# Experts stage of a four-layer block: steps of 256 rows of one expert, with W1 as the stationary operand of the first product

### What does this kernel compute?

```python
x = x + attention_0(layernorm(x), ctx)
x = x + quantised_mlp(layernorm(x))
x = x + attention_1(layernorm(x), ctx)
x = x + moe(layernorm(x))

def moe(x):
    scores = x @ Wr + br                       # 8 experts
    indicator = one_hot(top_k(scores, 2)).sum(-2)
    weights = softmax(where(indicator > 0, scores, -inf))
    out = 0
    for i in range(8):
        h = relu((x * indicator[i]) @ W1[i] + b1[i])   # 256 -> 1024
        out += (h @ W2[i] + b2[i]) * weights[i]        # 1024 -> 256
    return out
```

### What does the change do?

A step now takes 256 rows of one expert (TR = 256, Q = 2 blocks of 128), and the fixed number of steps is 39, which is 78 blocks of 128 rows where there were 72. In the first product, W1 (128x128) is the stationary operand and turned x (256 columns) the moving one, so that the inner layer comes out turned; the eight transposes of a tile, the copy `take_h` and the f32 copy `xT` are gone. The ReLU reads the product directly and applies the scale. The inner layer's product has one PSUM tile where it had two, the output's has two where it had one. On PE the order of a step is: first product of k+1, turning of x of k+2, second product of k. On VectorE it is: weighing of k-1, the weights' copies, splitting of the inner layer of k+1, low half of x of k+2. Each step makes two indirect adds, one after the other. The padding rows written at the end of each expert's region are 256 instead of 128.

```diff
 WN = D * HID // P
-CAP = T + P
+TR = 2 * P
+CAP = T + TR
 ROW = D + 2
-NTL = (2 * T + E * (P - 1)) // P + 1
-NTL += NTL % 2
+NTL = (2 * T + E * (TR - 1)) // TR
...
-            sp.dma_start(xs[E * CAP:E * CAP + P, :], pad[:, :]).then_inc(padded, 16)
+            for q in range(TR // P):
+                sp.dma_start(xs[E * CAP + q * P:E * CAP + (q + 1) * P, :], pad[:, :]).then_inc(padded, 16)
             sp.wait_ge(cnt_r, 1)
             for e in range(E):
                 n = nc.sync.value_load(cnt[0:1, e:e + 1], min_val=0, max_val=T)
-                sp.dma_start(xs[bass.ds(n + e * CAP, P), :], pad[:, :]).then_inc(padded, 16)
-            sp.wait_ge(padded, 16 * (E + 1))
+                for q in range(TR // P):
+                    sp.dma_start(xs[bass.ds(n + (e * CAP + q * P), P), :], pad[:, :]).then_inc(padded, 16)
...
     with Scope(nc, "ex") as s:
-        row = [s.sb(f"row{j}", [P, ROW]) for j in range(2)]
-        meta = [s.sb(f"meta{j}", [P, 2]) for j in range(2)]
-        mt = [s.sb(f"mt{j}", [P, 2]) for j in range(2)]
-        xT = s.sb("xT", [P, DT, P])
-        xT_hi, xT_lo = ([s.sb(f"xT_{n}{j}", [P, DT, P], F16) for j in range(2)] for n in ("hi", "lo"))
-        h = [s.sb(f"h{j}", [P, HID]) for j in range(2)]
-        hT = s.sb("hT", [P, HT, P])
-        hT_hi, hT_lo = ([s.sb(f"hT_{n}{j}", [P, HT, P], F16) for j in range(2)] for n in ("hi", "lo"))
-        yb = [s.sb(f"yb{j}", [P, D]) for j in range(2)]
-        yo = [s.sb(f"yo{j}", [P, D]) for j in range(2)]
-        b2s = s.sb("b2s", [P, E, D])
-        ps_t = s.ps("ps_t", [P, CH])
-        ps_h = [s.ps(f"ps_h{j}", [P, HID]) for j in range(2)]
-        ps_u = s.ps("ps_u", [P, HT, P])
-        ps_y = s.ps("ps_y", [P, CH])
-        b2_in, t_r, xf_r, xhi_r, xlo_r, h_mm, h_r, u_r, hf_r, hhi_r, hlo_r, y_mm, meta_r, mt_r, yb_r, yo_r, added = (
-            s.sem(n) for n in ("b2_in", "t_r", "xf_r", "xhi_r", "xlo_r", "h_mm", "h_r", "u_r", "hf_r", "hhi_r", "hlo_r",
+        row = [s.sb(f"row{j}", [P, Q, ROW]) for j in range(2)]
+        meta = [s.sb(f"meta{j}", [P, Q, 2]) for j in range(2)]
+        mt = [s.sb(f"mt{j}", [P, Q, 2]) for j in range(2)]
+        xT_hi, xT_lo = ([s.sb(f"xT_{n}{j}", [P, DT, TR], F16) for j in range(2)] for n in ("hi", "lo"))
+        hT = s.sb("hT", [P, HT, TR])
+        hT_hi, hT_lo = ([s.sb(f"hT_{n}{j}", [P, HT, TR], F16) for j in range(2)] for n in ("hi", "lo"))
+        yb = s.sb("yb", [P, Q, D])
+        yo = [s.sb(f"yo{j}", [P, Q, D]) for j in range(2)]
+        b2s = x_res[:, 0:E, :]
+        ps_t = s.ps("ps_t", [P, DT, TR])
+        ps_h = s.ps("ps_h", [P, HT, TR])
+        ps_y = [s.ps(f"ps_y{j}", [P, Q, D]) for j in range(2)]
...
+        def in_pairs(eng, lead, lag, step):
+
+            odd = NTL % 2
+            for k in range(-lead, 4 + odd):
+                step(k, k % 2)
+            with eng.Fori(2, NTL // 2 - 2, 1) as i:
+                for j in range(2):
+                    step(2 * i + (j + odd), (j + odd) % 2)
+            for k in range(NTL - 4, NTL + lag):
+                step(k, k % 2)
...
             def turn_x(i, j):
                 pe.wait_ge(row_in[j], 16 * (i // 2 + 1))
-                need(pe, xf_r, i)
-                need(pe, xhi_r, i)
+                need(pe, xlo_r, i)
                 for d in range(DT):
-                    last = nc.tensor.transpose(ps_t[:, d * P:(d + 1) * P], row[j][:, d * P:(d + 1) * P], ident[:, :])
+                    for q in range(Q):
+                        last = nc.tensor.transpose(ps_t[:, d, q * P:(q + 1) * P], row[j][:, q, d * P:(d + 1) * P], ident[:, :])
                 last.then_inc(t_r, 1)
 
             def up(i, j):
                 e = look_up(nc.tensor, 1, i, E - 1)
-                need(pe, xhi_r, i + 1)
-                need(pe, xlo_r, i + 1)
-                need(pe, h_r, i - 1)
+                pe.wait_ge(xhi_r, i + 1)
+                pe.wait_ge(xlo_r, i + 1)
                 whi, wlo = (x[:, :, :].rearrange("p e n -> p (e n)") for x in w1)
-                parts = [(xT_hi[j], whi), (xT_hi[j], wlo), (xT_lo[j], whi)]
-                for c in range(2):
-                    for n, (d, (a, b)) in enumerate((d, p) for d in range(DT) for p in parts):
-                        last = nc.tensor.matmul(ps_h[j][:, c * CH:(c + 1) * CH], a[:, d, :],
-                                                b[:, bass.ds(e * WN + d * HID + c * CH, CH)],
-                                                start=(n == 0), stop=(n == 3 * DT - 1))
-                last.then_inc(h_mm, 1)
-
-            def turn_h(i, j):
-                need(pe, h_r, i + 1)
                 for g in range(2):
                     need(pe, hf_r, 2 * (i - 1) + g + 1)
                     for n in range(4 * g, 4 * g + 4):
-                        last = nc.tensor.transpose(ps_u[:, n, :], h[j][:, n * P:(n + 1) * P], ident[:, :])
-                    last.then_inc(u_r, 1)
+                        m = 0
+                        for d in range(DT):
+                            for a, b in ((whi, xT_hi[j]), (whi, xT_lo[j]), (wlo, xT_hi[j])):
+                                last = nc.tensor.matmul(ps_h[:, n, :], a[:, bass.ds(e * WN + d * HID + n * P, P)], b[:, d, :],
+                                                        start=(m == 0), stop=(m == 3 * DT - 1))
+                                m += 1
+                    last.then_inc(h_mm, 1)
 
             def down(i, j):
                 e = look_up(nc.tensor, 1, i, E - 1)
-                need(pe, hhi_r, i + 1)
-                need(pe, hlo_r, i + 1)
-                need(pe, yb_r, i)
+                pe.wait_ge(hhi_r, i + 1)
+                pe.wait_ge(hlo_r, i + 1)
+                need(pe, yb_r, i - 1)
                 whi, wlo = (x[:, :, :].rearrange("p e n -> p (e n)") for x in w2)
-                for n in range(HT):
-                    for m, (a, b) in enumerate(((hT_hi[j], whi), (hT_hi[j], wlo), (hT_lo[j], whi))):
-                        last = nc.tensor.matmul(ps_y[:, 0:D], a[:, n, :], b[:, bass.ds(e * WN + n * D, D)],
-                                                start=(n == 0 and m == 0), stop=(n == HT - 1 and m == 2))
+                for q in range(Q):
+                    for n in range(HT):
+                        for m, (a, b) in enumerate(((hT_hi[j], whi), (hT_hi[j], wlo), (hT_lo[j], whi))):
+                            last = nc.tensor.matmul(ps_y[j][:, q, :], a[:, n, q * P:(q + 1) * P],
+                                                    b[:, bass.ds(e * WN + n * D, D)],
+                                                    start=(n == 0 and m == 0), stop=(n == HT - 1 and m == 2))
                 last.then_inc(y_mm, 1)
 
             def step(k, j):
                 if there(k + 1, NTL):
-                    up(k + 1, 1 - j)
+                    up(k + 1, (j + 1) % 2)
                 if there(k + 2, NTL):
                     turn_x(k + 2, j)
                 if there(k, NTL):
-                    turn_h(k, j)
-                if there(k - 1, NTL):
-                    down(k - 1, 1 - j)
-
-            in_steps(nc.tensor, NTL, 2, 1, step)
+                    down(k, j)
+
+            in_pairs(nc.tensor, 2, 0, step)
...
-            def split_x(i, j):
+            def high_x(i, j):
                 act.wait_ge(t_r, i + 1)
-                need(act, xlo_r, i)
-                nc.scalar.mul(xT[:, :, :], flat(ps_t), XN_SCALE).then_inc(xf_r, 1)
-                need(act, h_mm, i - 1)
-                nc.scalar.mul(xT_hi[j][:, :, :], flat(ps_t), XN_SCALE).then_inc(xhi_r, 1)
+                need(act, h_mm, 2 * (i - 1))
+                nc.scalar.mul(xT_hi[j][:, :, :], ps_t[:, :, :], XN_SCALE).then_inc(xhi_r, 1)
 
             def relu(i, j):
                 e = look_up(nc.scalar, 1, i, E - 1)
-                need(act, hlo_r, i)
                 for g in range(2):
-                    act.wait_ge(u_r, 2 * i + g + 1)
+                    act.wait_ge(h_mm, 2 * i + g + 1)
+                    need(act, hlo_r, i)
                     act.sem_inc(turned, 1)
                     for n in range(4 * g, 4 * g + 4):
-                        last = nc.scalar.activation(hT[:, n, :], ps_u[:, n, :], ACT.Relu,
-                                                    bias=b1T[:, bass.ds(e * HT + n, 1)])
+                        last = nc.scalar.activation(hT[:, n, :], ps_h[:, n, :], ACT.Relu,
+                                                    bias=b1T[:, bass.ds(e * HT + n, 1)], scale=unscale[:, 0, bass.ds(e, 1)])
                     last.then_inc(hf_r, 1)
 
             def step(k, j):
+                if there(k + 1, NTL):
+                    relu(k + 1, (j + 1) % 2)
                 if there(k + 2, NTL):
-                    split_x(k + 2, j)
-                if there(k, NTL):
-                    relu(k, j)
-
-            in_steps(nc.scalar, NTL, 2, 0, step)
+                    high_x(k + 2, j)
+
+            in_pairs(nc.scalar, 2, 0, step)
...
-            def take_h(i, j):
-                e = look_up(nc.vector, 1, i, E - 1)
```

(132 more changed lines are left out.)

### Where does the old version spend its time?

How to read it: one execution, slowest core, us unless ns; L and a number is a source line. 1 busy time by engine, 2 the same in 40 slices (tenths; PEclk the granted TensorE clock), 3 DMA queues, 4 the chain that set the end, 5 groups by cost and what they waited for, 6 DMA issues and landing times. The chain is left out here.

```text
span 1794.2 us, 31716 instructions
## 1 busy us (share of the span) xinstructions
PE 1377.9 (77%) x7807; PEld 940.4 (52%) x7808; DVE 1215.4 (68%) x2288; ACT 749.9 (42%) x1530; POOL 503.0 (28%) x419
## 2 busy tenths in 40 slices
PE   5789998269984009849969999534089999999993
PEld 3347776234431008715547777423057777777772
DVE  6847776862699896613657777578557777677772
ACT  0546664023444641100257777345234444444441
POOL 1057775000000000010027777146512222222221
PEclk9889999579998559955689999655589999999997
DMA  5000000100122520040012222377422222222224
GB/s 180 3 1 1 0 0 1 53 0 0 68 108 105 192 89 1 0 131 0 0 27 83 82 82 83 107 246 224 134 57 41 41 41 41 42 42 45 41 41 109
DMA packets 62799, 114.08 MB, mean 64 GB/s; under 512 B 8480, under 2 KB 48768, under 8 KB 62048
## 3 DMA queue, kind: packets, MB, share of 16 engines
q1 hardware_dynamic: 49312, 95.61, 16.5%
q0 software_dynamic: 13440, 17.90, 6.1%
HBM read 77.50 MB, written 40.18 MB: 66 GB/s over the span
## 5 line engine op out<-in xcount | busy, mean ns | idle before, releaser
L1812 POOL DMA_INDIRECT acc<-ex_yo,ex_mt x72 | 111.1, 1543 | 367.1 <-DVE ex_yo L1786 355.8
L549 PE MATMUL at_ps_s<-c_M,at_xnT_hi 128*128 (+1 forms) x512 | 160.9, 397 | 20.3 <-issue 13.3
L571 PE MATMUL at_ps_y<-c_VW,at_pT_hi 128*128 (+1 forms) x1024 | 171.1, 273 | 1.3 <-DVE main_x_res L669 1.3
L1193 PE MATMUL gm_bank<-f_WdT,f_xqT 128*128 128x256 f32 x384 | 87.2, 388 | 106.1 <-DVE f_xqT L1153 104.2
L1732 ACT ACTIVATE ex_hT<-ex_ps_u,e_b1T 128x128 f32<-128x128 f32 x576 | 156.9, 383 | 28.0 <-PE ex_ps_u L1689 25.2
L1700 PE MATMUL ex_ps_y<-e_w_hi,ex_hT_hi 128*128 x576 | 157.0, 273 | 2.8 <-DVE ex_yb L1781 2.8
L641 DVE TENSOR_REDUCE at_mx<-at_sc 128x16 f32<-128x960 f32 (+1 forms) x96 | 80.0, 861 | 113.9 <-ACT at_sc L602 113.9
L1700 PE MATMUL ex_ps_y<-e_w_lo,ex_hT_hi 128*128 x576 | 157.0, 273 | 0.0
L1700 PE MATMUL ex_ps_y<-e_w_hi,ex_hT_lo 128*128 x576 | 157.0, 273 | 0.0
L699 POOL TENSOR_TENSOR at_sc<-at_sc,at_ri 128x960 f32<-128x960 f32 (+1 forms) x96 | 127.4, 1341 | 59.5 <-DVE at_ri L664 59.5
L699 POOL TENSOR_TENSOR at_sc<-at_sc,at_mx 128x960 f32<-128x960 f32 (+1 forms) x96 | 127.3, 1340 | 54.7 <-DVE at_mx L641 54.7
(11 more groups left out here) (266 smaller groups left out, 3166.9 us busy)
## 6 DMA issues: line engine op xcount, KB each, us to landing
at_half<-in_L_ffn_W SPq DMA_DIRECT2D x32, 512.0 KB, 3.6
rt_stage<-in_L_ffn_W SPq DMA_DIRECT2D x32, 512.0 KB, 5.0
up_scratch<-gm_stg SPq DMA_DIRECT2D x16, 768.0 KB, 3.2
gm_stg<-up_scratch SPq DMA_DIRECT2D x16, 768.0 KB, 4.2
ex_row<-xs SPq DMA_DIRECT2D x72, 129.0 KB, 2.7
main_x_res<-in_x SPq DMA_DIRECT2D x8, 512.0 KB, 12.8
acc<-main_x_res SPq DMA_DIRECT2D x4, 1024.0 KB, 9.1
xs<-rt_pad SPq DMA_DIRECT2D x9, 129.0 KB, 3.1
```

What stands on the lines that cost most here:

```text
L549: last = nc.tensor.matmul(ps_s[j][:, c * CH:(c + 1) * CH], a[:, d, :], b[:, d, bass.ds(off + c * CH, CH)], start=(n == 0), stop=(n == 3 * ...
L571: last = nc.tensor.matmul(ps_y[:, 0:D], a[j][:, n, :], b[:, bass.ds(off + n * D, D)], start=(n == 0 and i == 0), stop=(n == NP - 1 and i = ...
L1193: last = nc.tensor.matmul(bank[i % 2][:, 0:D], lv[j][:, o, i * P:(i + 1) * P], WdT[:, o, :], start=(o == 0), stop=(o == FT - 1))
L1812: nc.gpsimd.indirect_dma_start(out=acc[:, :], out_offset=bass.IndirectOffsetOnAxis(ap=mt[j][:, 1:2].bitcast(U32), axis=0), in_=yo[j][:, :] ...
```

### How fast was the old version?

| | before |
|---|---|
| median of 3 runs | 1795.18 us (1793.95 to 1796.7) |
| profiled execution, its own time | 1795.96 us |
| its span in the trace | 1794.2 us |
| PE busy, whole span | 77% |
| DVE busy, whole span | 68% |
| experts stage, first transpose of PE | at 1304.94 us |
| experts stage, last product of PE read by DVE | at 1768.71 us |
| 1400 to 1700 us: PE busy, granted clock | 100%, 1.00 |
| 1400 to 1700 us: DVE, ACT, POOL busy | 71%, 45%, 24% |
| mean of one ReLU activation of 128x128 (L1732) | 383 ns |
| 128x256 ScalarE activation (L1721) | 384 ns |

### Did it help?

The kernel now needs 1.8% more time.

| | before | after |
|---|---|---|
| median | 1796.37 us (10 runs) | 1826.40 us (9 runs, 1821.22 to 1836.74) |
| profiled execution, its own time | 1795.96 us | 1821.04 us |
| its span in the trace | 1794.2 us | 1819.3 us |
| experts stage, first transpose of PE to its last product | 1304.9 to 1768.5 us: 463.6 | 1301.9 to 1785.1 us: 483.2 |
| from there to the end of the span | 25.7 us | 34.2 us |

The ratio after to before is 1.0178, with a 95% interval of 1.0154 to 1.0202: the change made the kernel slower, by about 30 us. The two profiled executions lie 25.1 us apart, and their traces place it: the stage begins 3.0 us earlier, lasts 19.6 us longer, and what follows it lasts 8.5 us longer.

A forecast was written before the change was run, and what follows sets the result against it. The prediction took TensorE as full, with a small wait on VectorE's order: 39 steps of about 11.25 us, 439 us against 454. With -15 for the stage, +7 tail and +1.5 padding, about -7 us: 1788 us, range 1774 to 1801.

The forecast's parts named there:

- What TensorE has to do: Experts stage: without the 0.87 us of transposes, TensorE issues 10.9 us per step of 256 rows, 424 us in 39 steps.
- The three steps more: Experts stage: rounding up to 78 blocks makes 39 steps, counted at full price, about 11.25 us each.
- The wait: Before each first product, TensorE waits for the low half of x behind VectorE's splitting: 6.05 us against 5.7, step about 11.25.
- four ReLUs of 128x256: On ScalarE, in the chain after the first product: the last four ReLUs take 1.3 us.
- The prediction's own counter-case: VectorE wait longer by 0.5 us, from slower PSUM reads or two-operand ReLUs: step 11.75 us, time about 1807 us.
- The low half of x: On VectorE, from PSUM after the splitting: from 0.48 to about 0.75 us for twice the elements.
- The tail: After the stage: two serial adds of 4.5 us and the previous step's queue cost about 7 us more.
- That they would fit into a step: Each step's indirect adds, 9.1 us and a start of about 1, stay within 11.25 us.
- The padding writes: Ahead of the stage: twice the padding writes cost perhaps 1 to 2 us more.

### Why was the prediction wrong?

The forecast was 1788 us, 7 us faster; measured were 1826 us, 30 us slower (ratio 1.0178, 1.0154 to 1.0202).

**The main cause.** In each step (37 times in 39 steps) TensorE loses 1.23 us waiting for the low half of x of a later step, which VectorE makes only after it has split the inner layer of the step before, which it can do only after the last four ReLUs. With nothing changed but VectorE's order, the low half of x first, the kernel took 1772.07 us where the changed kernel took 1826.40 (51 us less by the ratios to the kernel before, 48 by the spans), a step fell from 12.16 to 10.92 us, and TensorE was full again. Taking this wait away gave back the whole loss of 30 us and 20 us more.

**What TensorE has to do: right.** The forecast was 10.9 us of issued work in a step of 256 rows, by taking away the eight transposes (0.87 us per 128 rows) and doubling the rest. With the wait removed a step took 10.92 us.

**The three steps more: right.** 78 blocks in place of 72 were counted at full price. With 36 steps the span was 36.3 us shorter, 12.1 us a step. The changed kernel needs 12.16 / 2 = 6.08 us per 128 rows against 6.30, which in 72 blocks saves 16 us, and the six blocks more cost 36 us. The sum, 20 us more, is what the stage lost (483.2 against 463.6 us, with a fill that differs little).

**The wait: mechanism right, size wrong. This is the step that failed.** The prediction named this very chain, from the end of the first product over ScalarE, the last four ReLUs, the two splitting passes and the low half of x back to TensorE, and gave it 6.05 us against 5.7 us of TensorE's own work. The trace has 5.68 us of own work and 6.91 us of chain:

| part | forecast, us | measured, us |
|---|---|---|
| to the start of the ReLUs | 0.2 | 0.40 |
| four ReLUs of 128x256 | 1.3 | 1.94 |
| the two splitting passes, to the start of the low half | 3.55 | 3.53 |
| low half of x | 0.75 | 0.68 |
| back to TensorE | 0.25 | 0.36 |
| sum of the chain | 6.05 | 6.91 |
| TensorE's own work | 5.7 | 5.68 |
| wait (sum less own work) | 0.35 | 1.23 |

The error of 0.86 us looks small in 12, but the wait is a difference of two nearly equal times, and it came out at more than three times its forecast; in the 39 steps that the forecast counted, 0.88 us more in each are 34 us. The traces have the same: the stage was forecast 15 us shorter and came out 19.6 us longer. 1788 + 34 = 1822 us is within 5 us of the measured median and within 1 us of the profiled execution (1821.04), which is in part luck, since two smaller errors behind the stage and ahead of it (1.5 us too little for the tail, some 4.5 us too much for the padding and the start) go against each other. The prediction's own counter-case, a wait longer by 0.5 us and 1807 us, was the right direction and still too small.

**Why the ReLUs were too short.** Three quarters of the error (0.64 us) is theirs. The forecast gave four of them 1.3 us without saying from what. That is near what four of ScalarE's 256-element scalings, 384 ns each, would take (an estimate: 1.2 us, if neighbours overlap by 0.10 us as the new ReLUs do, four of 563 ns in 1.94 us); but the scaling has no per-partition operand and the new ReLU has two, the bias and now the scale. The traces give a ladder for 256 elements from PSUM: none (the scaling) 384 ns, one (bias; the run with a constant scale) 475 ns, two 563 ns. So moving the scale into the ReLU was not free: with a constant scale the four ReLUs took 1.57 us and not 1.94, and the kernel 1807.68 us (ratio 1.0075), 18 us less than with the operand. The profile before had a sign of it: a ReLU of 128x128 took 383 ns there, as long as the scaling of twice its elements. The Trainium skill (ScalarE: Activation LUTs, What ACT_TABLE_LOAD costs) has 186 ns and 0.833 ns per element for an activation over 128 rows with constant scale and bias, and about 93 ns more for each per-partition operand; an estimate by it is 585 ns for this ReLU, where the trace has 563.

**The low half of x: about right, from the wrong row.** It was scaled up from 0.48 us, which is VectorE's weighing of the output, a pass over 128x256 from PSUM. The low half itself took 418 ns before the change, from SBUF. The 0.75 us forecast for the new pass, from PSUM and twice as wide, came out at 0.68.

**The tail: about right.** Forecast were 7 us more, from two adds in series and the queue of the step before; from TensorE's last product to the end it was 34.2 us against 25.7, so 8.5 us more. With one add in a step the span was 8.6 us shorter, and TensorE's wait stayed (25.8 us in 300 against 26.3), so the adds cost the tail and nothing in the steps. That they would fit into a step was right too.

**The padding writes: their cost was not seen.** 1 to 2 us were added for writing twice the padding ahead of the stage. The traces, before and after, have the writes and the first load of rows:

```profile
1271.19 8.21 SPq L1332 DMA_DIRECT2D xs<-rt_pad  x8
1302.84 1.49 SPq L1651 DMA_DIRECT2D ex_row<-xs  x2
```

```profile
1269.47 13.65 SPq L1334 DMA_DIRECT2D xs<-rt_pad  x16
1299.20 0.41 SPq L1652 DMA_DIRECT2D ex_row<-xs  x1
```

Issuing them took 5.4 us longer, but was over 16 us before the first load. The stage began 3.0 us earlier (1301.9 against 1304.9 us), and 1.7 us of that were there when these writes began. The five profiles with 256-row steps have the start between 1300.4 and 1301.9 us. Where the rest comes from was not tested.

What stays open: the median of the changed kernel lies 5 us above its profiled execution, and its runs spread from 1821 to 1837 us, more than those of the kernel before beside them (1793 to 1799). No run here tells why.

### What carries over to other kernels?

When an engine's queue holds work of two steps, put first what the bottleneck engine needs first: the low half of x (0.68 us) ahead of the splitting (3.5 us), whose result is not needed until a whole first product later, was worth 48 us of span. When a wait is forecast as the difference of two nearly equal sums, give the range the error of the sums and not of the difference: 14% on a 6 us chain more than tripled the wait. Before work is fused into an instruction on such a chain, look whether it brings an operand, and count how many more fixed steps a larger tile makes at the worst-case bound; here 36 against 39 was 36 us.

### What did the runs show of the hardware?

Idle time in the filling of the pipeline cost twice. In the changed kernel TensorE was idle for 6.1 us before its second first product, and the granted clock of the next stretch was 0.50 (1.2 GHz), then 1.00 (2.4 GHz). Each row has the stretch and its length, busy us and instructions of PE (TensorE), PE's weight loads, VectorE, ScalarE and GpSimd, then the granted clock, the DMA share and GB/s:

```profile
1312.00:1318.10 6.10, 0.06 (x1) 0.00 (x0) 4.26 (x5) 2.26 (x5) 0.00 (x0) 0.72 0.00 0
1318.20:1321.30 3.10, 3.10 (x15) 2.20 (x16) 0.00 (x0) 0.00 (x0) 0.00 (x0) 0.50 0.32 85
1322.00:1325.00 3.00, 3.00 (x30) 2.70 (x28) 0.00 (x0) 1.93 (x4) 0.00 (x0) 1.00 0.02 5
```

15 matmuls in 3.1 us against 30 in 3.0 us: about 1.6 us lost at the lower clock. With the low half of x made first, TensorE was idle for 3.1 us at that place; it started at 1.00, and the clock fell within 0.6 us (first row below). In the kernel before it was idle for 1.9 us there, and the clock stayed at 1.00 (second row):

```profile
1315.20:1318.30 3.10, 3.10 (x17) 2.17 (x15) 2.78 (x4) 0.00 (x0) 0.00 (x0) 0.50 0.00 0
1313.30:1316.30 3.00, 3.00 (x16) 1.70 (x17) 0.09 (x1) 0.00 (x0) 0.00 (x0) 1.00 0.17 44
```

The waits of about 1.1 us in each step did not lower it either: the granted clock from 1400 to 1700 us was 1.00 with them as without.
